# Attention on one Trainium2 core: value matmuls of two steps together, a third buffer of transposed probabilities, other steps for scores and projections

### Which function is being tuned?

```python
q = qkv[..., :Q_DIM].reshape(B, S, NUM_Q_HEADS, HEAD_DIM).transpose(0, 2, 1, 3)
k = jnp.repeat(k, NUM_QUERIES, axis=1)
v = jnp.repeat(v, NUM_QUERIES, axis=1)
bias = ALIBI_SLOPES[:, None, None] * rel[None, :, :]
scores = jnp.einsum('bhqd,bhkd->bhqk', q, k) / math.sqrt(HEAD_DIM)
scores = scores + bias[None]
scores = jnp.where(causal[None, None], scores, -jnp.inf)
attn = jax.nn.softmax(scores, axis=-1)
out = jnp.einsum('bhqk,bhkd->bhqd', attn, v)
out = out.transpose(0, 2, 1, 3).reshape(B, S, Q_DIM)
return out @ W_out
```

### What does the change do?

The value matmuls of two steps are issued together at every even step, so that an odd step has transposes without values; the transposed probabilities have a third buffer. Score tiles, the projections for the next head, and the output projection move to other steps; reciprocals of a step's tiles are taken together, one step later; GpSimd builds the bias tables of the next head ahead of the last scaling for group 3, not after it. The amounts of arithmetic are the same.

```diff
-    pt = [[take(CH) for _ in range(2)] for h in range(2)]
+    pt = [[take(CH) for _ in range(3)] for h in range(2)]
-    FIRST_TILES = 15
-    PROJ_STEP = 3
+    FIRST_TILES = 14
+    TILE_PLAN = {1: [(1, (0, 1)), (1, (2, 3)), (1, (4, 5)), (1, (6, 7)), (2, (0,)), (2, (1, 2)), (2, (3,)), (2, (4, 5))],
+                 0: [(1, (6,)), (1, (7,)), (1, ()), (1, ())]}
+    PROJ_PLAN = {0: {3: 0}, 1: {4: 1, 5: 2, 6: 3}}
+
+    def proj_at(k, s, last):
+        n = PROJ_PLAN[k % 2].get(s)
+        return None if last or n is None else 4 * (k // 2) + n
     def tiles_at(gg, k, s, last):
-        if k % 2:
-            ahead, ii = (1, (2 * s, 2 * s + 1)) if s < 4 else (2, (2 * s - 8, 2 * s - 7) if s < 7 else (6,))
-        else:
-            ahead, ii = 1, (7,) if s == 0 else ()
+        ahead, ii = TILE_PLAN[k % 2][s]
...
@@ GpSimd
-        def scale_group(gg, k):
-            c = k % 2
-            for j in range(4):
-                for h in range(2):
...
+        def scale_tile(gg, k, i):
+            c, j, h = k % 2, i // 2, i % 2
+            pool.wait_ge(sem("rowinv_ready"), TILES * gg + 8 * k + i + 1)
+            apart()
+            g.tensor_scalar(probs[c][j][h], probs[c][j][h], rowinv[:, 8 * c + i:8 * c + i + 1], 1.0, ALU.mult, ALU.mult).then_inc(sem("probs_ready"), 1)
         def body(gg, first, last):
             for k in range(4):
-                if k == 3 and not last:
-                    pool.wait_ge(sem("biased_ready"), TILES * gg + TILES)
-                    bias_tables(gg + 1)
-                if k < 3:
-                    scale_group(gg, k + 1)
-                elif not last:
-                    scale_group(gg + 1, 0)
+                ng, nk = (gg, k + 1) if k < 3 else (gg + 1, 0)
+                if k == 3 and last:
+                    continue
+                for i in range(8):
+                    if k == 2 and i == 7 and not last:
+                        pool.wait_ge(sem("biased_ready"), TILES * gg + TILES)
+                        bias_tables(gg + 1)
+                    scale_tile(ng, nk, i)
@@ ScalarE
-                    A(pt[0][s % 2][:, lo:CH], bank[4][:, lo:CH], ACT.Copy).then_inc(sem("ptA_copied"), 1)
-                    if s == 0 and not (first and k == 0):
-                        act.wait_ge(sem("av_done"), 2 + E_)
-                        out_copy(4 * gg + k - 1)
+                    A(pt[0][(step0[k] + s) % 3][:, lo:CH], bank[4][:, lo:CH], ACT.Copy).then_inc(sem("ptA_copied"), 1)
                     for ng, nk, i, _ in tiles_before(gg, k, s, first, last):
                         exp_tile(ng, nk, i)
+                    if s == 0 and not (first and k == 0):
+                        act.wait_ge(sem("av_done"), 3 + E_)
+                        out_copy(4 * gg + k - 1)
@@ VectorE
+                    if s == 2 and not (first and k == 0):
...
+                        add_head(4 * gg + k - 1, (k - 1) % 4)
                     for ng, nk, i, T in tiles_at(gg, k, s, last):
                         bias_tile(ng, nk, i, T)
-                        if i >= 2:
-                            row_inverse(T - 2, nk % 2, i - 2)
...
+                    before = tiles_before(gg, k, s, first, last)
+                    if before:
+                        _, nk, i, T = before[-1]
+                        row_inverse(T, nk % 2, i, len(before))
@@ TensorE
+        def values_pair(gg, k, s):
+            E_ = STEPS * gg + step0[k] + s
+            if s:
+                values(E_ - 2, k, s - 2, 4 * gg + k, 16 * gg + 16)
+                values(E_ - 1, k, s - 1, 4 * gg + k, 16 * gg + 16)
+            else:
+                values(E_ - 2, (k - 1) % 4, steps[k - 1] - 2, 4 * gg + k - 1, 0)
+                values(E_ - 1, (k - 1) % 4, steps[k - 1] - 1, 4 * gg + k - 1, 0)
         def body(gg, first, last):
             for k in range(4):
                 for s in range(steps[k]):
                     turn(gg, k, s)
-                    if s:
-                        values(E_ - 1, k, s - 1, 4 * gg + k, 16 * gg + 16)
-                    elif not (first and k == 0):
-                        values(E_ - 1, (k - 1) % 4, steps[k - 1] - 1, 4 * gg + k - 1, 0)
+                    if s % 2 == 0 and not (first and k == 0 and s == 0):
+                        values_pair(gg, k, s)
                     tiles = tiles_at(gg, k, s, last)
...
-                    if s == 0 and not (first and k == 0):
+                    if s == 1 and not (first and k == 0):
...
-                        project_out(4 * gg + k - 1, 8 * gg + (8 if last or k < 2 else 12))
-                    if k % 2 and PROJ_STEP <= s < PROJ_STEP + 4 and not last:
-                        n = 2 * (k - 1) + s - PROJ_STEP
+                        project_out(4 * gg + k - 1, 8 * gg + 8 + (0 if last else (0, 1, 4, 5)[k]))
+                    n = proj_at(k, s, last)
+                    if n is not None:
...
                         proj(gg + 1, n, k // 2)
```

More of the change, by code:

```diff
@@ L321, in _ @@
             for b in range(B):
-                sp.wait_ge(sem("av_done"), 2 + STEPS * g + 12 * (b + 1))
+                sp.wait_ge(sem("av_done"), 3 + STEPS * g + 12 * (b + 1))
                 sp.dma_start(v_head[b][:, :, :], v_all[:, 8 * b:8 * b + 8, bass.ds(g * HEAD + HEAD, HEAD)]).then_inc(sem(f"v_loaded{b}"), 16)
@@ L404, in _ @@
         bias_tables(0)
-        scale_group(0, 0)
+        for i in range(8):
+            scale_tile(0, 0, i)
         def body(gg, first, last):
             for k in range(4):
-                if k == 3 and not last:
-                    pool.wait_ge(sem("biased_ready"), TILES * gg + TILES)
-                    bias_tables(gg + 1)
-                if k < 3:
-                    scale_group(gg, k + 1)
-                elif not last:
-                    scale_group(gg + 1, 0)
+                ng, nk = (gg, k + 1) if k < 3 else (gg + 1, 0)
+                if k == 3 and last:
+                    continue
+                for i in range(8):
+                    if k == 2 and i == 7 and not last:
+                        pool.wait_ge(sem("biased_ready"), TILES * gg + TILES)
+                        bias_tables(gg + 1)
+                    scale_tile(ng, nk, i)
         heads(pool, body)
@@ L529, in body @@
                     act.wait_ge(sem("av_done"), E_ + 1)
-                    A(pt[0][s % 2][:, lo:CH], bank[4][:, lo:CH], ACT.Copy).then_inc(sem("ptA_copied"), 1)
-                    if s == 0 and not (first and k == 0):
-                        act.wait_ge(sem("av_done"), 2 + E_)
-                        out_copy(4 * gg + k - 1)
+                    A(pt[0][(step0[k] + s) % 3][:, lo:CH], bank[4][:, lo:CH], ACT.Copy).then_inc(sem("ptA_copied"), 1)
                     for ng, nk, i, _ in tiles_before(gg, k, s, first, last):
                         exp_tile(ng, nk, i)
-                    if k % 2 and PROJ_STEP <= s < PROJ_STEP + 4 and not last:
-                        proj_hi(gg + 1, 2 * (k - 1) + s - PROJ_STEP, k // 2)
+                    if s == 0 and not (first and k == 0):
[3 more added lines that the diff above has]
+                    if n is not None:
+                        proj_hi(gg + 1, n, k // 2)
         heads(act, body)
-        act.wait_ge(sem("av_done"), 2 + STEPS * KV_HEADS)
+        act.wait_ge(sem("av_done"), 3 + STEPS * KV_HEADS)
         out_copy(4 * KV_HEADS - 1)
@@ L809, in bias_tile, with row_inverse @@
                                    op0=ALU.add, op1=ALU.min, accum_out=negmax[:, 8 * c + i:8 * c + i + 1]).then_inc(sem("biased_ready"), 1)
-        def row_inverse(T, c, i):
+        def row_inverse(T, c, i, m=1):
             dve.wait_ge(sem("probs_exp"), T + 1)
-            V.reciprocal(rowinv[:, 8 * c + i:8 * c + i + 1], rowsum[:, 8 * c + i:8 * c + i + 1]).then_inc(sem("rowinv_ready"), 1)
+            cols = slice(8 * c + i - m + 1, 8 * c + i + 1)
+            V.reciprocal(rowinv[:, cols], rowsum[:, cols]).then_inc(sem("rowinv_ready"), m)
         dve.sem_inc(sem("ptB_copied"), 1)
@@ L822, in _ @@
                 row_inverse(T - 2, (T - 2) // 8, (T - 2) % 8)
+        row_inverse(FIRST_TILES - 1, 1, 5, 2)
         def add_head(m, k):
@@ L837, in body @@
                     dve.wait_ge(sem("av_done"), E_ + 1)
-                    V.tensor_copy(pt[1][s % 2][:, lo:CH], bank[5][:, lo:CH]).then_inc(sem("ptB_copied"), 1)
-                    for ng, nk, i, T in tiles_at(gg, k, s, last):
-                        bias_tile(ng, nk, i, T)
-                        if i >= 2:
-                            row_inverse(T - 2, nk % 2, i - 2)
[L843 to L847, removed]
-                    if s == 0 and not (first and k == 0):
+                    V.tensor_copy(pt[1][(step0[k] + s) % 3][:, lo:CH], bank[5][:, lo:CH]).then_inc(sem("ptB_copied"), 1)
+                    if s == 2 and not (first and k == 0):
                         if k == 1:
@@ L851, in body @@
                         add_head(4 * gg + k - 1, (k - 1) % 4)
-                    if k % 2 and PROJ_STEP <= s < PROJ_STEP + 4 and not last:
```

(32 more changed lines are left out.)

### What does the profiler show before the change?

The page is one execution under the profiler, slowest core; times in us unless marked ns, Lnnn a source line. Parts: engine busy times, 40 slices in busy tenths (PEclk is TensorE's granted clock), DMA queues, the critical chain, the costliest instruction groups (busy, mean ns, idle before and its releaser), DMA issues.

```text
span 1798.1 us, 26200 instructions
## 1 busy us (share of the span) xinstructions
PE 1629.1 (91%) x7190; PEld 883.0 (49%) x7190; DVE 1120.0 (62%) x2681; ACT 1035.2 (58%) x2099; POOL 434.3 (24%) x632
## 2 busy tenths in 40 slices
PE   5759857799999999999999999999999869999994
PEld 3324313355555555555555655555555434344441
DVE  5452853467767767767767767766766455555544
ACT  3334552466666666666666666666666545654444
POOL 2000000233433433433443433443443200000000
PEclk8979988699999999999999999999999989999997
DMA  2000000000000000000000000000000100000000
GB/s 80 0 0 0 1 5 19 3 7 12 17 6 10 16 6 10 14 7 10 12 10 10 6 16 10 6 16 10 6 16 8 46 1 1 0 0 0 1 0 23
DMA packets 53954, 18.99 MB, mean 11 GB/s; under 512 B 43308, under 2 KB 52889, under 8 KB 53913
## 3 DMA queue, kind: packets, MB, share of 16 engines
q1 hardware_dynamic: 53912, 18.49, 3.9%
HBM read 9.04 MB, written 1.05 MB: 6 GB/s over the span
## 4 chain that ended last, share of the span: by engine, by line
PE 83%; ACT 7%; DVE 6%; issue 1%; SPq 1%; DMA 0%; POOL 0%; DVEq 0%; ACTq 0%; POOLq 0%
PE bank L1148 17%; PE bank L1135 15%; PE scores_ps L1109 10%; PE scores_ps L1110 7%; PE bank L1098 7%; PE scores_ps L1239 4%; PE bank L1156 4%; PE bank L1215 3%; PE bank L1239 3%; PE scores_ps L1092 2%; PE scores_ps L971 1%; ACT ot L520 1%; SPq L303 1%; PE scores_ps L1023 1%; PE scores_ps L1051 1%
## 5 line engine op out<-in xcount | busy, mean ns | idle before, releaser
L400 POOL TENSOR_SCALAR AR<-AR,rowinv 128x640 f32<-128x640 f32 (+7 forms) x512 | 381.6, 749 | 684.7 <-DVE rowinv L813 672.3
L808 DVE CUSTOM_DVE_ANT_0 AR<-scores_ps,AR 128x640 f32<-128x640 f32 (+7 forms) x512 | 382.3, 751 | 174.7 <-PE scores_ps L1110 150.7
L506 ACT ACTIVATE AR<-AR,negmax 128x640 f32<-128x640 f32 (+7 forms) x512 | 390.9, 768 | 6.8 <-DVE negmax L808 6.6
L1135 PEld LDWEIGHTS bank<-consts,AR 128*128 128x128 f32 x2304 | 266.1, 141 | 166.1 <-issue 97.7
L1148 PE MATMUL bank<-AR,v_head 128*64 128x512 f32 (+3 forms) x1536 | 332.2, 511 | 0.0
L1135 PE MATMUL bank<-consts,AR 128*128 128x128 f32 x2304 | 319.9, 275 | 1.5 <-ACT AR L530 1.5
L530 ACT ACTIVATE AR<-bank 128x512 f32<-128x512 f32 (+3 forms) x384 | 187.9, 489 | 222.6 <-PE bank L1135 218.4
L838 DVE COPY AR<-bank 128x512 f32<-128x512 f32 (+3 forms) x384 | 212.0, 552 | 82.9 <-PE bank L1135 76.2
L1109 PE MATMUL scores_ps<-k_hi,qA 128*128 128x512 f32 (+3 forms) x384 | 157.6, 410 | 3.4 <-DVE negmax L808 1.9
L1109 PEld LDWEIGHTS scores_ps<-k_hi,qA 128*128 128x128 f32 x384 | 72.3, 188 | 174.8 <-issue 104.1
L1109 PE MATMUL scores_ps<-k_hi,qB 128*128 128x512 f32 (+3 forms) x384 | 136.9, 357 | 0.0
(11 more groups left out here) (272 smaller groups left out, 2063.8 us busy)
## 6 DMA issues: line engine op xcount, KB each, us to landing
v_head<-AR SPq DMA_DIRECT2D x32, 256.0 KB, 2.9
wq<-in_L_attn_W_qkv SPq DMA_DIRECT2D x16, 64.0 KB, 1.8
wk<-in_L_attn_W_qkv SPq DMA_DIRECT2D x32, 32.0 KB, 1.8
wo<-in_L_attn_W_out SPq DMA_DIRECT2D x16, 64.0 KB, 1.8
out<-AR SPq DMA_DIRECT2D x4, 256.0 KB, 2.8
AR<-in_L_wmod SPq DMA_DIRECT2D x2, 384.0 KB
AR<-in_L_ffn_expert_w SPq DMA_DIRECT2D x1, 768.0 KB
AR<-in_L_ffn_expert_w SPq DMA_DIRECT2D x1, 512.0 KB
```

Source lines behind the costliest of these rows:

```text
L400: g.tensor_scalar(probs[c][j][h], probs[c][j][h], rowinv[:, 8 * c + i:8 * c + i + 1], 1.0, ALU.mult, ALU.mult).then_inc(sem("probs_ready"), 1)
L506: A(probs[c][j][h], biased[i % 2][:, 0:width[c][j]], ACT.Exp, scale=-1.0, bias=negmax[:, 8 * c + i:8 * c + i + 1], accum_out=rowsum[:, 8 * ...
L808: V.tensor_tensor_reduce(out=biased[i % 2][:, 0:n], in0=sp_[:, 0:n], in1=bias_tab[h][:, S - n:S], scale=-HEAD ** -0.5, scalar=3e38, op0=AL ...
L1135: t = nc.tensor.transpose(bank[4 + h][:, j * P:(j + 1) * P], probs[c][j][h][:, s * P:(s + 1) * P], ident)
```

### What were the times without the change?

| | before |
|---|---|
| median of three runs | 1803.16 us |
| the profiled execution's span | 1798.1 us |
| TensorE busy | 1629.1 us (91%) |
| VectorE busy | 1120.0 us (62%) |
| ScalarE busy | 1035.2 us (58%) |
| GpSimd busy | 434.3 us (24%) |

### What was predicted before the run?

The prediction took TensorE to bound the kernel: 1803 us, less 48 for value blocks removed by pairing, plus 27 for the stall behind GpSimd's bias tables, gave 1782 us. It predicted 1780 us, range 1752 to 1808.

### Faster or slower?

Slower: a run takes 3.0% more time than it did.

The changed kernel takes 1857.65 us, the median of four runs (1853.35 to 1860.23), beside 1802.85 us for the kernel before: a ratio of 1.0303, 95% interval 1.0278 to 1.0328. It is slower by 55 us; the forecast was 1780 us.

What follows compares the result with a forecast made beforehand.

Steps and rivals of the forecast that it cites:

- TensorE bounds the loop, and gaps in its stream set the time: Attention loop: TensorE is busy nine tenths or more in most slices, so time its stream loses between groups counts.
- The pairing saves 0.25 us per block, 3.0 us per head, 48 us: Around value matmuls: 12 of 24 blocks per head vanish, each saving 0.25 us; 48 us over 16 heads.
- 0.2 to 0.38 us that the forecast read at its borders: TensorE's stream before the change: a value block costs this much beyond its columns, in fixed time and switches around it.
- The tables stall TensorE for 1.8 us per head, 27 us: Group 3: GpSimd builds bias tables before scaling tile 7, stalling TensorE 1.8 us once per head, 27 us over 15 heads.
- The chain: From group 2's start: last scores 4.7 us, bias 6.0, exp 7.4, tables 10.1, tile 7 scaled 11.3; TensorE wants it at 9.5.
- Elsewhere the third buffer, the projection at step 3 and the other score tiles cover the copies: Rest of the attention loop: copies are hidden behind other work, so no further loss entered the sum.
- The strongest counter-case: Switch costs stay, saving only 19 us; tile 7 chain stalls both group boundaries, 2 us more: 1841 us; slower given 0.15.
- The odds: Whole kernel: faster by over 0.5% 0.72, within 0.5% 0.13, slower 0.15.

### Why was the prediction wrong?

The main cause of the slowdown is one moved block on GpSimd: the next head's bias tables, 2.6 us, now stand ahead of the scaling of the last probability tile (tile 7) of group 3, the last of a head's four groups, which TensorE is about to transpose. With only this put back the changed kernel took 1806.8 us instead of 1857.7, and with only this done to the kernel before, that went from 1800.9 to 1863.7 us. The second cause is the next head's projection weights, which arrive 1.5 us after TensorE could use them: fetching them earlier as well brought 1806.8 us down to 1783.1.

**TensorE bounds the loop, and gaps in its stream set the time: right.** Before, its matmuls waited 5.0 us in 968. Waits, switches and the clock on TensorE add up to the measured head: 68.2 us, less 4.3 for the blocks removed, plus 4.1 for the tables' wait and the clock behind it, 1.5 for the weights and about 2.4 for three waits for VectorE make 71.9 us, and 71.84 were measured. The 4.3 and the 2.4 are estimates, from 0.36 us per block and from 0.8 to 0.9 us from start to start per wait.

**The pairing saves 0.25 us per block, 3.0 us per head, 48 us: the place of the saving was right, and its size too, in part by luck.** In the repaired schedule (tables last, weights early) the kernel took 1783.1 us with the pairs and 1833.8 us without them, 50.7 us or 0.27 us per block. In the stream a removed block saves 0.36 us, near the upper end of the 0.2 to 0.38 us that the forecast read at its borders. The forecast took 0.25 from the lower part of that range and had no term for new waits; what takes part of the 0.36 back is just such a wait, that of the projections for VectorE, which every paired kernel had and no unpaired one. In the schedule of before, the pairing alone lost time: 1831.8 us against 1805.1. A page's rule stands behind the mechanism: the Trainium skill, page "TensorEngine Tiling (Array Packing)", section "Key Properties", says "Changing tiling mode (not just tile) drains the TensorE". The value matmuls are the only ones in the attention loop with 64-column weights, and the trace agrees: transposes take 0.17 us less ahead of scores than ahead of values, and two value blocks together take 0.16 us less than two apart. No run changed the width of the weights alone, so that the mode is the reason is not shown.

**The tables stall TensorE for 1.8 us per head, 27 us: the mechanism was right, the size was not, and half the cost was left out.** The chain was foretold as tile 7 scaled 11.3 us after the start of the group before (group 2), with TensorE there at 9.5. The trace has that group start at 673.63, tile 7 scaled at 685.08, 11.45 us in, and TensorE there at 9.0: 2.5 us lost from start to start. Not foreseen was the clock. After the wait the granted clock falls to 0.50 (1.2 GHz) and is still 0.60 over 688.0 to 689.4 us, and the transposes, values and scores up to 689.41 take 1.6 us longer than the same ones of group 1 without their wait, so 4.1 us per head instead of 1.8. In the same kernel, one stretch from tables to tables at the full clock took 70.27 us and the next, with the same waits, 71.90. Building the tables last returned 3.1 us per head, since a wait of 0.7 us for VectorE's copy, which the stall had hidden, came in its place, 0.9 us from start to start. The Trainium skill, page "TensorE: Matmul & The Clock Gate", section "What's actually happening", has the default state throttled, with activity releasing it; the clock of 1.00 before the wait and 0.50 behind it fit that.

**"Elsewhere the third buffer, the projection at step 3 and the other score tiles cover the copies": this step failed.** The projection (the first matmuls that make the next head's queries) was taken as cover for a copy; whether it has its own inputs was not asked. It now runs at step 3 of a head's first group, four steps earlier than before. Its weights are fetched behind the values and the output weights, whose last use moved one step later: it started 1.5 us late in each head. With the weights fetched early as well, the kernel went from 1806.8 to 1783.1 us. The projection also burdens the engines that it was to give time to: ScalarE and VectorE must first split its result, VectorE in two instructions of 0.69 us, so the copy of the next transposes comes 0.7 us late, which in the repaired kernel happens twice per head. The new schedule without the pairs has this wait too (0.9 us). Two later projections wait 0.67 us each for VectorE to finish such a split; these waits came with the pairing, in the old schedule as well as in the new. The four waits, 2.7 us per head as shown, are still in the 1783.1 us.

**The strongest counter-case, that the switch costs stay and the stall grows, to 1841 us:** it named the right side, by one of its two reasons. The stall grew; but the switch costs did go, and what outweighed that saving was the stall together with the clock, the late weights and the waits for VectorE, which it did not have. Per head: the loop went from 68.19 to 71.84 us; with the tables built last 68.7; with the weights early too, 66.9.

**The odds** (slower only 0.15) followed from the size of the stall and from the copies and projections put at nothing. With the 2.5 us of wait and the 1.6 us of clock in it, 61 us instead of 27, the same sum gives 1803 - 48 + 61 = 1816 us. The late weights, 1.5 us per head, add 24 us. The remaining 18 us were not measured apart; waits for VectorE that the 48 us do not already contain are their likely source.

### What carries over to other kernels?

Where two blocks of a bound engine are merged, the work that stood between them was also covering something: list every copy, load and split whose cover goes, and for each block moved in as new cover ask when its own inputs arrive. The pairing alone took 1831.8 us, the new schedule alone, with its two orders mended, 1833.8, and both together 1783.1: neither half says what the whole is worth. In-order helpers such as GpSimd and the load queue deserve a line each in such a sum, for moving 2.6 us of work ahead of one tile, on an engine that is busy 24% of the time, cost 51 us here, nearly the 55 us that the whole change lost.

### What did the runs show of the hardware?

- A wait shown as 2.35 us on TensorE can cost 2.5 us or over twice that. With the weights early and the tables in their new place, all heads have the same wait and the same instructions, yet a head takes 68.57 us at a clock of 1.00 early in the loop and 71.61 to 71.63 us at 0.95 later: 3.0 us for the clock alone. So a saving elsewhere can be lost again, as there, where fetching the weights early gained 16.5 us instead of some 24. What decides when the clock falls was not tried and stays open.
- The 2.15 us wait for GpSimd in the otherwise unchanged kernel before brought the same fall (0.59 over the next 3.8 us), while the waits of up to 1.7 us with the tables last left the loop's clock at 1.00.
- The idle time shown ahead of a matmul understates the loss: a wait shown as 0.70 us delayed the next transposes by 0.90 from start to start, and one shown as 2.35 by 2.52.
